# Leaf layers: the third tree's scatter in the leaves' block, last additions in pieces, rows loaded two groups ahead

**Trace summary.** One profiled execution on the slowest core, in us unless ns is written; L12 is line 12 of the kernel. 1 busy time (PEld: TensorE's weight loads), 2 busy tenths in 40 slices (PEclk: granted clock), 3 DMA queues, 4 the chain that ended last, 5 costly groups with the idle time before them and its releaser, 6 DMA issues. The chain is left out here.

```text
span 3765.4 us, 58759 instructions
## 1 busy us (share of the span) xinstructions
PE 3169.7 (84%) x21542; PEld 1463.5 (39%) x21546; DVE 2394.5 (64%) x4132; ACT 1770.7 (47%) x3303; POOL 328.1 (9%) x503
## 2 busy tenths in 40 slices
PE   5998855599995276734999999999899899999997
PEld 2444312223332155622444444444344344444443
DVE  4775884588884633333566666667545577777776
ACT  2665310247773032412566666666222466666663
POOL 1110000200001535132000000000000000000000
PEclk7998977789998688867999999999999899999998
DMA  3001017410002187034000000000200000000000
GB/s 102 27 27 37 5 45 172 106 54 27 15 1 116 36 247 224 6 105 135 18 13 13 7 13 13 13 7 7 76 30 20 30 12 12 11 11 11 11 12 14
DMA packets 133981, 173.14 MB, mean 46 GB/s; under 512 B 19032, under 2 KB 104168, under 8 KB 131048
## 3 DMA queue, kind: packets, MB, share of 16 engines
q1 hardware_dynamic: 111696, 140.62, 12.7%
q10 hardware_dynamic: 15936, 16.83, 1.6%
q0 software_dynamic: 6144, 12.86, 1.1%
HBM read 110.55 MB, written 42.53 MB: 41 GB/s over the span
## 5 line engine op out<-in xcount | busy, mean ns | idle before, releaser
L903 DVE TENSOR_REDUCE a_neg_max<-a_s_ps 128x1 f32<-128x1024 f32 x512 | 627.0, 1225 | 174.9 <-PE a_s_ps L765 174.6
L871 ACT ACTIVATE a_probs<-a_s_ps,a_neg_max 128x1024 f32<-128x1024 f32 x512 | 572.9, 1119 | 13.0 <-DVE a_neg_max L903 13.0
L765 PE MATMUL a_s_ps<-a_keys,a_q_own 64*128 64x512 f32 x1024 | 554.8, 622 | 25.3 <-issue 14.7
L835 PE MATMUL a_o_ps<-a_probsT,a_values 128*64 128x512 f32 x2048 | 564.3, 615 | 0.0
L913 DVE COPY a_probsT<-a_t_ps 128x512 f32<-128x512 f32 x512 | 354.0, 691 | 329.3 <-PE a_t_ps L848 329.2
L765 PE MATMUL a_s_ps<-a_keys,a_q_swap 64*128 64x512 f32 x1024 | 554.9, 622 | 0.0
L882 ACT COPY a_probsT<-a_t_ps 128x512 f32<-128x512 f32 x512 | 299.5, 585 | 494.0 <-PE a_t_ps L848 487.2
L848 PEld LDWEIGHTS a_t_ps<-all_ident,a_probs 64*128 64x128 f32 x8192 | 295.5, 138 | 417.7 <-issue 412.5
L848 PE MATMUL a_t_ps<-all_ident,a_probs 64*128 64x64 f32 x8192 | 365.3, 229 | 0.4 <-DVE a_probsT L913 0.3
L518 DVE TENSOR_REDUCE a2m_part_max<-a2m_m_ps 128x1 f32<-128x512 f32 x512 | 318.4, 683 | 50.7 <-PE a2m_m_ps L366 46.7
L487 ACT ACTIVATE a2m_probs<-a2m_s_ps 128x512 f32<-128x512 f32 x512 | 265.7, 603 | 131.9 <-PE a2m_s_ps L391 131.8
(11 more groups left out here) (429 smaller groups left out, 4181.0 us busy)
## 6 DMA issues: line engine op xcount, KB each, us to landing
f1f_gates<-f_fs SPq DMA_DIRECT2D x64, 256.0 KB, 9.3
a_q_swap<-a_q_own SPq DMA_DIRECT2D x64, 256.0 KB, 3.6
f3q_slots<-f3qt_zeros SPq DMA_DIRECT2D x12, 816.0 KB, 10.3
f3ql_block_rows<-f3q_slots SPq DMA_DIRECT2D x36, 272.0 KB
f3ql_w<-in_f_qkv_w ACTq DMA_DIRECT2D x72, 128.5 KB, 2.9
f3ql_w<-in_f_qkv_w SPq DMA_DIRECT2D x72, 128.5 KB, 3.4
f3q_results<-f3ql_result SPq DMA_DIRECT2D x36, 256.0 KB, 3.8
f_gates<-f_gate_rows SPq DMA_DIRECT2D x8, 912.0 KB
```

Of the source, the lines that this page charges most:

```text
L765: mm = nc.tensor.matmul(s_ps[:, n % 2, half * W:(half + 1) * W], q[half], keys[b][half * DH:(half + 1) * DH, 0 if shared_keys else e, :], ...
L835: mm = nc.tensor.matmul(o_ps[half * DH:(half + 1) * DH, :], values[vb][:, kt, 0:DH] if shared_keys else values[vb][:, kt, e * DH:(e + 1) * ...
L871: nc.scalar.activation(probs[:, n % 4, :], s_ps[:, n % 2, :], ACT.Exp, bias=neg_max[:, n % 4:n % 4 + 1], accum_out=den[:, at % 4, n % 4:n ...
L903: nc.vector.tensor_reduce(neg_max[:, n % 4:n % 4 + 1], s_ps[:, n % 2, :], AX_X, ALU.max, negate=True).then_inc(max_ready, 1)
```

**Old kernel.**

| what | value |
|---|---|
| median of 3 runs | 3778.16 us (3769.72 to 3779.87) |
| profiled execution | 3767.45 us, span 3765.4 us |
| busy over the span | PE 84%, DVE 64%, ACT 47%, POOL 9% |
| stretch 1340 to 1480 us (loop of f3q): busy | PE 106.83 us, DVE 50.66, ACT 53.82, POOL 55.23 |
| the same stretch: granted clock, DMA share, rate | 0.96, 0.93, 264 GB/s |
| stretch 1690 to 1730 us (loop of f3f): PE, clock, DMA share, rate | 31.02 us, 1.00, 0.80, 225 GB/s |

**Computes.**

```python
def _fff(x, nw, nb, w1, b1, w2, b2, act):
    node = jnp.zeros(x.shape[:2], dtype=jnp.int32)
    for _ in range(DEPTH):
        logit = jnp.einsum('bsd,bsd->bs', x, nw[node]) + nb[node]
        node = 2 * node + 1 + (logit > 0).astype(jnp.int32)
    leaf = node - NN
    h = act(jnp.einsum('bsd,bsdl->bsl', x, w1[leaf]) + b1[leaf])
    return jnp.einsum('bsl,bsld->bsd', h, w2[leaf]) + b2[leaf]
...
q, k, v = (_fff(xn, ..., relu) for each of three trees)
att = softmax(q @ k.T / sqrt(D))
y = xn + att @ v
return y + _fff(y, f_nw, f_nb, f_w1, f_b1, f_w2, f_b2, gelu)
```

**Patch.** The slot numbers are rearranged so that slot p of block c in a group lies at row 4p + c: a group's rows and results are then one run of four rows per partition. The last tree's scatter (if there is more than one tree) moves from the routing block to the start of GpSimd's part of the leaves' block, and SyncE waits for it one loop before the tree's groups. A group's rows are loaded two groups ahead of its weights, and wait for the transposes of the group that used the buffer, not for its last matmuls. The last tree's addition is done in four pieces, each after its own gathers; with `onto` the residual and the biases are added ahead of it, and the separate block of two additions is gone.

```diff
--- before.py
+++ after.py
@@ -1612,7 +1612,7 @@
                     add(NG - 1)
 
 
-def leaf_layers(nc, name, y_tok, yT, outs, w, act_fn, consts):
+def leaf_layers(nc, name, y_tok, yT, outs, w, act_fn, consts, onto=None):
 
 
 
@@ -1626,9 +1626,11 @@
     GROUPS = len(outs) * BLOCKS // 4
     ROW = D + SUB
     T = len(outs)
+    EARLY = max(1, T - 1)
     I32 = mybir.dt.int32
     slots = nc.dram_tensor(f"{name}_slots", [T * BLOCKS * P, ROW], F32, kind="Internal").ap()
     results = nc.dram_tensor(f"{name}_results", [T * BLOCKS * P, D], F32, kind="Internal").ap()
+
     with Scope(nc, name) as outer:
         rows = outer.sb("rows", [P, T, NT, ROW])
         slot_of = outer.sb("slot_of", [P, T, NT], I32)
@@ -1656,6 +1658,8 @@
             place = m.sb("place", [P, NT, TILES])
             spot = m.sb("spot", [P, 3, NT])
             by_sub = m.sb("by_sub", [P, NT, SUB])
+            linear = m.sb("linear", [P, NT], I32)
+            pieces = m.sb("pieces", [P, 3, NT], I32)
             l_ps = m.ps("l_ps", [P, 4, W])
             rank_ps = m.ps("rank_ps", [P, 2, W])
             count_ps = m.ps("count_ps", [P, 2, W])
@@ -1809,21 +1813,31 @@
                         dve.drain()
                         nc.vector.tensor_reduce(spot[:, 2, :], place[:], AX_X, ALU.add)
                         dve.drain()
-                        nc.vector.tensor_copy(slot_of[:, n, :], spot[:, 2, :]).then_inc(routed, 1)
+                        nc.vector.tensor_copy(linear[:], spot[:, 2, :])
+                        dve.drain()
+                        nc.vector.tensor_scalar(pieces[:, 0, :], linear[:], P - 1, 2, ALU.bitwise_and,
+                                                ALU.logical_shift_left)
+                        nc.vector.tensor_scalar(pieces[:, 1, :], linear[:], 7, 3, ALU.logical_shift_right,
+                                                ALU.bitwise_and)
+                        nc.vector.tensor_scalar(pieces[:, 2, :], linear[:], 9, 9, ALU.logical_shift_right,
+                                                ALU.logical_shift_left)
+                        dve.drain()
+                        nc.vector.tensor_tensor(pieces[:, 0, :], pieces[:, 0, :], pieces[:, 1, :], ALU.bitwise_or)
+                        dve.drain()
+                        nc.vector.tensor_tensor(slot_of[:, n, :], pieces[:, 0, :], pieces[:, 2, :],
+                                                ALU.bitwise_or).then_inc(routed, 1)
 
                 @block.gpsimd
                 def _(pool):
                     pool.wait_ge(rows_copied, T)
-                    for n in range(T):
-
+                    pool.wait_ge(cleared, 16 * 4 * T)
+                    for n in range(EARLY):
                         pool.wait_ge(routed, n + 1)
-
-                        pool.wait_ge(cleared, 16 * 4 * T)
                         for t in range(NT):
                             nc.gpsimd.indirect_dma_start(slots,
                                                          bass.IndirectOffsetOnAxis(slot_of[:, n, t:t + 1], 0),
                                                          rows[:, n, t, :], None).then_inc(moved, 16)
-                    pool.wait_ge(moved, 16 * NT * T)
+                    pool.wait_ge(moved, 16 * NT * EARLY)
 
 
         with Scope(nc, name + "l") as m:
@@ -1859,6 +1873,9 @@
             out_copied = m.sem("out_copied")
             stored = [m.sem(f"stored{r}") for r in range(R)]
             gathered = [m.sem(f"gathered{n}") for n in range(T)]
+            last_moved = m.sem("last_moved")
+            bias_in = m.sem("bias_in")
+            last_in = [m.sem(f"last_in{g}") for g in range(NG)]
             LOOPS = GROUPS // Q
 
             def load_weights(engine, k, q, which):
@@ -1871,28 +1888,45 @@
             with nc.Block() as block:
                 @block.sync
                 def _(sp):
-                    def load(k, q):
-
+                    def rows_of(k, q):
+
+                        if not isinstance(k, int) or k >= Q:
+                            sp.wait_ge(sub_out, k - Q + 1)
+                        sp.dma_start(block_rows[:, q, :, :].rearrange("p c n -> p (c n)"),
+                                     slots[bass.ds(k * 4 * P, 4 * P), :].rearrange("(p c) n -> p (c n)", p=P)
+                                     ).then_inc(rows_in[q], 16)
+
+                    def weights_of(k, q):
                         sp.wait_ge(out_full, k + 1)
-                        sp.dma_start(block_rows[:, q, :, :],
-                                     slots[bass.ds(k * 4 * P, 4 * P), :].rearrange("(c p) n -> p c n", p=P)
-                                     ).then_inc(rows_in[q], 16)
-
                         load_weights(sp, k, q, (0, 1))
 
                     def store(k, r):
                         sp.wait_ge(out_copied, k + 1 + R)
-                        sp.dma_start(results[bass.ds(k * 4 * P, 4 * P), :].rearrange("(c p) n -> p c n", p=P),
-                                     result[:, r, :, :]).then_inc(stored[r], 16)
+                        sp.dma_start(results[bass.ds(k * 4 * P, 4 * P), :].rearrange("(p c) n -> p (c n)", p=P),
+                                     result[:, r, :, :].rearrange("p c n -> p (c n)")).then_inc(stored[r], 16)
 
                     sp.dma_start(ident_bf[:], consts["ident_bf"]).then_inc(const_in, 16)
                     sp.dma_start(widen[:], consts["widen"]).then_inc(const_in, 16)
-                    for q in range(Q):
-                        load(q, q)
-                    with sp.Fori(1, LOOPS) as i:
+                    def body(i, first=False, last=False):
                         for q in range(Q):
-                            load(Q * i + q, q)
-                            store(Q * i + q - Q, q % R)
+                            k = Q * i + q
+                            if not (last and q >= Q - 2):
+                                rows_of(k + 2, (q + 2) % Q)
+                            weights_of(k, q)
+                            if not first:
+                                store(k - Q, q % R)
+
+                    rows_of(0, 0)
+                    rows_of(1, 1)
+                    body(0, first=True)
+                    loops = EARLY * BLOCKS // 4 // Q - 1
+                    with sp.Fori(1, loops) as i:
+                        body(i)
+                    if EARLY < T:
+                        sp.wait_ge(last_moved, 16 * NT)
+                        with sp.Fori(loops, LOOPS - 1) as i:
+                            body(i)
+                    body(LOOPS - 1, last=True)
                     for q in range(Q):
                         store(GROUPS - Q + q, q % R)
 
@@ -2044,24 +2078,42 @@
                     dve_out(GROUPS - 2, GROUPS // 2 - 1, Q - 2)
                     dve_out(GROUPS - 1, GROUPS // 2 - 1, Q - 1)
 
-                    for n in range(T):
+                    for n in range(T - 1):
                         dve.wait_ge(gathered[n], 32 * NT)
                         nc.vector.tensor_tensor(outs[n][:], outs[n][:], rows[:, n, :, 0:D], ALU.add)
+                    dve.wait_ge(bias_in, 16 * NT)
+                    if onto is not None:
+                        x, xn = onto
+                        nc.vector.tensor_tensor(x[:], x[:], xn[:], ALU.add)
+                        dve.drain()
+                        nc.vector.tensor_tensor(x[:], x[:], outs[T - 1][:], ALU.add)
+                        dve.drain()
+                    to = outs[T - 1] if onto is None else x
+                    for g in range(NG):
+                        tiles = slice(4 * g, 4 * g + 4)
+                        dve.wait_ge(last_in[g], 64)
+                        nc.vector.tensor_tensor(to[:, tiles, :], to[:, tiles, :], rows[:, T - 1, tiles, 0:D], ALU.add)
 
                 @block.gpsimd
                 def _(pool):
+                    if EARLY < T:
+                        for t in range(NT):
+                            nc.gpsimd.indirect_dma_start(slots,
+                                                         bass.IndirectOffsetOnAxis(slot_of[:, T - 1, t:t + 1], 0),
+                                                         rows[:, T - 1, t, :], None).then_inc(last_moved, 16)
+                        pool.wait_ge(last_moved, 16 * NT)
 
                     for n in range(T):
                         for t in range(NT):
                             nc.gpsimd.indirect_dma_start(outs[n][:, t, :], None, w["b2"],
                                                          bass.IndirectOffsetOnAxis(leaf_of[:, n, t:t + 1], 0)
-                                                         ).then_inc(gathered[n], 16)
+                                                         ).then_inc(gathered[n] if n < T - 1 else bias_in, 16)
                         for r in range(R):
                             pool.wait_ge(stored[r], 16 * (BLOCKS // 4 // R) * (n + 1))
                         for t in range(NT):
```

(10 more changed lines are left out.)

**Predicted.** Three places in the leaf layers' two calls were taken to set the end: routing block, tail, loop of groups. Savings of 18 + 8 + 4 + 9 = 39 us, taken as 37, gave 3741 us, range 3727 to 3756.

**Effect.** The kernel now needs 1.1% less time.

The changed kernel takes 3741.95 us (median of 5 runs, 3734.12 to 3749.07) against 3779.87 us for the kernel before (3769.72 to 3785.54): 37.9 us less, a ratio of 0.989 with an interval of 0.9871 to 0.9909. The forecast was 3741 us.

The account below looks back on a forecast made before the run.

Parts of the forecast that it names:

- the scatter: Routing block of the three-tree call: moving the last tree's scatter out shrinks 26.1 us to about 4; net about 18 off.
- the loops: Loop of groups: loading ahead saves about 2 us per call at the start, steady row waits about 7 and 2 us.
- the two ends: Tails behind the last gather: about 6.5 us off in the one-tree call, 1.7 us in the three-tree call.
- the 2 us taken off for competition: Sum of 39 us taken as 37, since the moved scatter competes with the first groups' loads.
- the change of blocks: End of the three-tree call's routing block: about 4 us of block change remain of the 26.1 us stretch.
- The longer slot arithmetic: Routing: about five small dependent operations more per tree, 1 us per tree with drains, 4 us in all.
- The strongest way to the other side: Scatter and bias gathers hold up first transfers and gathers; with longer routing all is lost, about 3785 us; slower: chance 0.02.
- Long runs: Loop: rows and results in longer runs relieve the DMA engines, buying only the row waits, about 7 and 2 us.
- The end of f3f: One-tree call's tail: two additions move ahead of the last gather, one is cut in four; about 6.5 us off.
- The end of f3q: Three-tree call's tail: the last addition cut in four saves 1.7 us.

**Why the prediction was right, and where its steps were off.**

The time fell to 3741.95 us, 1 us from the 3741 us that was forecast. The main cause was foreseen: a scatter no longer stands between two blocks. That the sum came out to 1 us is luck. In the stretches of the leaf layers the scatter gave 22.0 us where 18 were forecast and the loops 15.5 where 13 were, the two ends only 3.6 where 8 were, and nothing was found of the 2 us taken off for competition; these stretches lost 41.3 us between the two traces, the medians 37.9.

**The scatter: the main cause, right in mechanism, mis-sized.** Before, the block that finds the slots ended only when GpSimd had scattered the third tree's 16 tiles, long after VectorE had written the slot numbers: 26.13 us from there to the leaves' first load. The change does that scatter beside the leaves' work and the stretch is 0.45 us. The forecast left 4 us for the change of blocks. That step was wrong: before, 5.76 us passed behind GpSimd's last scatter, its landing included, and with GpSimd idle the next block begins 0.45 us after VectorE's last operation starts. The longer slot arithmetic was put at 1 us per tree, 4 us in all; its operations take 0.9 us per tree. f3q's routing grew by 3.7 us, of which they explain 2.7 at most: with the old slot order and no arithmetic it was still 100.89 us, 2.3 above before, and where the rest comes from is open. So the net was 22.0 us against 18 forecast. With the scatter put back alone the stretch was 26.11 us and the kernel took 3760.42 us, 18.5 us more than the changed one (23.5 in the leaf layers' stretches): about half of what was gained. The 2 us that were taken off because the moved scatter would compete with the first groups' loads weren't found: f3q's loop was 155.23 us with it and 156.37 without. The strongest way to the other side, that GpSimd's extra 20 us would hold up the loop and the gathers behind it, didn't come about, but nearly: GpSimd had stood idle for 7.40 us ahead of the third tree's gathers, and now goes into them straight from the biases (0.31 us).

**The loop: right in what to change, wrong in how it pays.** The claim was that a chain through TensorE, ScalarE and VectorE sets the pace and that only the waits for rows can be won: 9 us in f3q, 4 in f3f. The loops fell by 13.0 and 2.5 us. With rows loaded late again and nothing else undone f3q's was 168.36 us, all of the gain lost; with only the long runs undone it was 157.00, nearly all kept. So loading ahead is the cause. What the forecast had wrong is the price of a wait: it counted TensorE's idle time and put its clock at nothing. The whole loop before and after, in one line each (busy us and count for PE, PEld, DVE, ACT and POOL, then granted clock, DMA share, GB/s):

```profile
1322.36:1491.25 168.89, 129.62 (x900) 104.76 (x900) 58.55 (x145) 61.68 (x180) 73.32 (x78) 0.91 0.89 254
```

```profile
1310.68:1466.60 155.92, 119.38 (x900) 98.45 (x900) 58.11 (x145) 62.15 (x180) 87.26 (x93) 0.96 0.90 281
```

TensorE's waits for rows in it, 9.6 us, are gone, but its waits for VectorE's flags grew from 27.3 to 33.6 us, so that it sits idle only 2.7 us less. The same 900 matmuls are busy for 119.38 us in place of 129.62, at a mean granted clock of 0.96 in place of 0.91: 10.2 of the 13.0 us are matmuls that ran shorter. With the rows loaded late the loss of 13.1 us was 6.9 us of matmuls (126.25 us, at 0.93) and 6.3 of idle time, so the shares are rough: half or more is matmuls that ran shorter. How a wait can cost more than itself shows in the timeline before, at the last group:

```profile
1481.78 1.11 PE L1906 MATMUL f3ql_y_ps<-all_ident,f3ql_block_rows 128*128 128x128 f32 x4 [2.17 <-DMA f3ql_block_rows<-f3q_slots]
...
1483.03 2.08 PE L1920 MATMUL f3ql_h_ps<-f3ql_turned_rows,f3ql_w 128*128 128x128 f32 x8
...
1486.36 1.06 PE L1920 MATMUL f3ql_h_ps<-f3ql_turned_rows,f3ql_w 128*128 128x128 f32 x8
```

Behind a wait of 2.17 us eight matmul pieces took 2.08 us where the next eight of that product took 1.06. The granted clock from 1482 to 1486 us was 0.62 in the mean, so a good part of these 4 us ran at the lower of the two levels, 1.2 GHz; from 1340 to 1480 us it was 0.96, nearly all at 2.4 GHz. Not every wait has this price: behind one of 1.19 us for rows, at 1429.97 us, the eight pieces took 1.16 us. Which waits pull the clock down, and whether any one of them does, was not tested.

**Long runs: right that they buy little.** They were forecast to buy only the row waits, and no part of that shows: with the old slot order, arithmetic and all else as changed, the kernel took 3740.48 us. The packets fell from 133981 to 97120, and the short runs keep the DMA engines busy for 0.98 of the time where the long ones take 0.92, but loaded ahead the rows come in time either way. The Trainium skill's page "DMA: Bandwidth & Descriptors" (section Specifications) names 512 B as the least transfer for line rate, and the runs here were 512 and 544 B long. No run here shows whether that holds: the loop sets the rate, 284 GB/s with these runs against 287 with those four times as long.

**The end of f3f: right in mechanism, too large.** Forecast 6.5 us, measured 4.9. Two whole additions moved ahead of the gathers and now fall on the first of them, which took 2.60 us in place of 0.94; 6.5 less 1.66 is 4.84. With the additions put back alone the first gather took 0.94 us and the end was 33.09 us instead of 28.42. The Trainium skill's page "SBUF — State Buffer" (section Who interferes with whom) says that a VectorE instruction with two SBUF inputs contends with a GpSimd instruction that reads SBUF, over ports that are locked for one of them at a time; the trace agrees: the addition ran until 1711.33 us, the gather, started at 1709.55, until 1712.15. The same section tells of a probe in which such additions didn't stall a transfer; here one did, 2.60 us against 0.94, and the measurement decides.

**The end of f3q: wrong.** Cutting the last addition was to save 1.7 us; the end grew by 1.3. The step that failed is that the last addition ends this block. From GpSimd's last gather to the next block's first matmul it is 8.18 us before, and 9.49 us after, and still 9.49 with the last addition whole again (2.29 us in place of 0.69). GpSimd had issued 96 indirect transfers in this block before and 112 after, since the scatter moved into it. With the scatter back, 96 transfers and the pieces kept, it is 8.18 us again; with 32 bias gathers left out, 80 transfers, 6.88 us. In f3f, where GpSimd issues 32, the last addition does end the block: the next layer's first load follows it by 1.95 us (1.71 before, 1.80 with the additions put back), so there the cut paid.

**What to carry to other kernels.**

When work moves off the path between two blocks, look at what the emptied engine did at its block's end as well: that goes too, and it turns up where the work lands. A load issued further ahead can be worth more than the idle time in the profile: compare TensorE's busy time for the same matmuls, and its granted clock, as well as its waits. Before an addition is cut into pieces, find which engine ends the block, and what the additions that move forward will run beside.

**What the runs showed of the hardware.**

Where GpSimd ends a block, the block's end took some 0.08 us longer for each indirect transfer that GpSimd had issued in it. Behind its last one the next block began after 3.11 us with 16 transfers (f3f's routing block, before), 5.76 us with 48 (f3q's), and in f3q's leaves' block after 6.88 us with 80, 8.18 with 96 and 9.49 with 112: (5.76 - 3.11) / 32 = 0.083 and (9.49 - 6.88) / 32 = 0.082 us each. The value at 80 was forecast from the other two. The two lines start at different heights; the routing blocks also wait for the landing of the last scatter, which may be why, but that was not tested. What GpSimd does in that time no row shows.

A whole addition of two SBUF tensors on VectorE (128x2048, 2.29 us) holds back an indirect transfer that GpSimd starts while it runs: the gather ends 0.8 us after the addition does (1712.15 and 1711.33 us; in f3q before the change 1496.47 and 1495.65). The short pieces didn't: the gathers that started within 0.07 us of an addition of 0.69 to 0.74 us took their usual 0.94 to 0.95 us.
